# Involution on one core: the two weights groups of a block change their places in TensorE's program

## The edit

`weights(s, par, 1)`, the weights of rows 2 and 3 of block s, goes from behind the gather of row 3 of block s - 1 to between the gathers of its rows 2 and 3. `weights` of pair 0 of block s + 1 is no longer issued at the start of its own step, but one step ahead, in front of `gather_last(s, par, 1)`; the first block's stays where it was. For that `fill(s + 1, 1 - par, 1)` goes ahead of it, so that both stand between `depthwise` and the gather of row 1. The order of all other engines' programs is unchanged.

```diff
@@ -1101,13 +1101,15 @@
                         return
-                    weights(s, par, 0)
+                    if first(s, 1):
+                        weights(s, par, 0)
                     if before:
                         gather_last(s - 1, 1 - par, 2)
                         gather(s - 1, 1 - par, 2)
+                    weights(s, par, 1)
+                    if before:
                         gather_last(s - 1, 1 - par, 3)
                         gather(s - 1, 1 - par, 3)
-                    weights(s, par, 1)
                     if nxt2:
                         y_of(s + 2, par)
                     if nxt:
@@ -1116,10 +1118,10 @@
                     gather(s, par, 0)
                     if nxt:
                         depthwise(s + 1, 1 - par)
+                        fill(s + 1, 1 - par, 1)
+                        weights(s + 1, 1 - par, 0)
                     gather_last(s, par, 1)
                     gather(s, par, 1)
-                    if nxt:
-                        fill(s + 1, 1 - par, 1)
```

## The program it belongs to

```python
def involution(x, w1, b1, wd, bd, w2, b2):          # x: group-normalised
    y = einsum('oc,bchw->bohw', w1, x) + b1         # 256 -> 64 channels
    y = depthwise_conv3x3(y, wd) + bd
    w = einsum('oc,bchw->bohw', w2, y) + b2         # 64 -> 9 taps x 16 groups
    w = w.reshape(B, G, K, K, H, W)
    xp = pad(x.reshape(B, G, GC, H, W))
    for kh in range(K):
        for kw in range(K):
            out = out + xp[:, :, :, kh:kh+H, kw:kw+W] * w[:, :, kh, kw][:, :, None]
    return out

x = x + involution(_gn(x), ...)
x = x + attention(_gn(x), ...)      # softplus features, 8 heads; untouched by the change
```

## The kernel as it stood

| | |
|---|---|
| median of 3 runs | 6508.54 us (6506.11 to 6511.02) |
| the profiled execution | 6509.88 us, its span 6507.7 us |
| TensorE (PE) busy | 6107.0 us, 94% |
| VectorE (DVE) busy | 5453.0 us, 84% |
| ScalarE (ACT) busy | 4662.0 us, 72% |
| GpSimd (POOL) busy | 3236.8 us, 50% |
| granted TensorE clock | 0.987 of full speed |

### One profiled run, no edit

How to read it: one execution, slowest core, us unless ns; L and a number is a source line. 1 busy time by engine, 2 the same in 40 slices (tenths; PEclk the granted TensorE clock), 3 DMA queues, 4 the chain that set the end, 5 groups by cost and what they waited for, 6 DMA issues and landing times.

```text
span 6507.7 us, 145677 instructions
## 1 busy us (share of the span) xinstructions
PE 6107.0 (94%) x42804; PEld 5085.2 (78%) x42804; DVE 5453.0 (84%) x8356; ACT 4662.0 (72%) x9729; POOL 3236.8 (50%) x2564
## 2 busy tenths in 40 slices
PE   4999999999999999999999999899999999999999
PEld 3878778787787877878778786787877878778786
DVE  7998789887898868988689886898878988789875
ACT  3766877668776687766877669676696766967668
POOL 3970359603686036950369504794047930479304
PEclk9999999999999999999999999999999999999999
DMA  3002630027300272002720128101280012800125
GB/s 113 0 13 74 212 127 0 19 74 226 108 0 24 74 241 88 0 29 73 253 71 0 33 81 261 52 0 38 78 279 33 0 43 88 280 17 0 47 86 181
DMA packets 494902, 555.72 MB, mean 85 GB/s; under 512 B 26004, under 2 KB 291608, under 8 KB 494744
## 3 DMA queue, kind: packets, MB, share of 16 engines
q1 hardware_dynamic: 489032, 542.74, 26.2%
q10 hardware_dynamic: 5712, 11.01, 0.5%
HBM read 273.94 MB, written 268.70 MB: 83 GB/s over the span
## 4 chain that ended last, share of the span: by engine, by line
PE 67%; POOL 13%; DVE 10%; issue 5%; ACT 1%; DVEq 1%; DMA 1%; POOLq 1%; ACTq 0%; SPq 0%
PE ps L1160 14%; POOL place L393 11%; PE ps L1142 10%; PE ps L1182 10%; PE ps L1219 7%; DVE arena L782 7%; PE ps L1071 6%; PE ps L1043 6%; PE ps L1230 3%; PE ps L1150 3%; PE ps L1063 3%; POOL place L397 2%; PE ps L1022 2%; PE ps L1031 2%; DVE arena L802 1%
## 5 line engine op out<-in xcount | busy, mean ns | idle before, releaser
L782 DVE TENSOR_TENSOR arena<-ps,arena 128x512 f32<-128x512 f32 (+2 forms) x2304 | 2399.9, 1096 | 237.5 <-PE ps L1063 235.4
L393 POOL TENSOR_TENSOR place<-arena 128x768 f32<-128x768 f32 x1024 | 1868.8, 1825 | 400.7 <-DVE arena L782 380.3
L417 POOL TENSOR_TENSOR arena<-arena 128x512 f32<-128x512 f32 x512 | 641.3, 1274 | 2711.8 <-ACT arena L588 2711.8
L1160 PE MATMUL ps<-arena 128*128 128x257 f32 x4096 | 1008.8, 389 | 14.4 <-DVE arena L867 14.4
L1071 PE MATMUL ps<-turns,place 128*128 128x128 f32 x6144 | 861.9, 277 | 162.2 <-POOL place L397 152.4
L1071 PEld LDWEIGHTS ps<-turns,place 128*128 128x128 f32 x6144 | 693.5, 141 | 232.9 <-POOL place L397 232.9
L1160 PEld LDWEIGHTS ps<-arena 128*128 128x128 f32 x4096 | 735.0, 189 | 124.8 <-DVE arena L867 20.3
L397 POOL TENSOR_TENSOR place<-place,arena 128x256 f32<-128x256 f32 x1024 | 748.6, 731 | 147.1
L1142 PE MATMUL ps<-wk_parts,arena 128*128 128x256 f16 x6144 | 754.9, 273 | 3.1 <-DVE arena L852 3.1
L506 ACT ACTIVATE arena<-arena 128x512 f32<-128x512 f32 x512 | 323.8, 632 | 574.1 <-DVE arena L860 574.1
L1142 PEld LDWEIGHTS ps<-wk_parts,arena 128*128 128x128 f16 x6144 | 599.8, 98 | 144.0 <-DVE arena L852 13.2
(11 more groups left out here) (134 smaller groups left out, 10135.7 us busy)
## 6 DMA issues: line engine op xcount, KB each, us to landing
x_store<-arena SPq DMA_DIRECT2D x512, 256.0 KB, 2.3
out_dram<-X SPq DMA_DIRECT2D x256, 512.0 KB, 3.3
X<-x_in SPq DMA_DIRECT2D x235, 512.0 KB, 4.4
arena<-x_store SPq DMA_DIRECT2D x384, 256.0 KB, 3.1
place<-x_store SPq DMA_DIRECT2D x128, 256.0 KB, 3.7
arena<-x_in ACTq DMA_DIRECT2D x21, 512.0 KB, 5.1
X<-arena SPq DMA_DIRECT2D x21, 512.0 KB, 3.6
place<-wv_in SPq DMA_DIRECT2D x8, 256.0 KB, 2.8
```

The lines of the kernel that those rows point to most:

```text
L393: ins = nc.gpsimd.tensor_tensor(sums[:, r % 2, :, :], prod[:, r, 0:KW, :], prod[:, r, 2 * KW:TAPS, :], ALU.add)
L417: nc.gpsimd.tensor_tensor(q_sb[:, par, h, :], q_sb[:, par, h, :], q_act[:, par, h, :], ALU.add).then_inc(q_ready, 1)
L782: return nc.vector.tensor_tensor(taps[:, rows, kws, :].rearrange("p h k (g c) -> p h k g c", c=GC), weight[:, r % 2, rows, kws, :].unsquee ...
L1160: ins = mm(ps[:, KX_BANK + h, 0:XO], k_sb[:, par, t, h * P:(h + 1) * P], xt_sb[:, par, t, :], start=(first(u, 1) and t == 0), stop=(isinst ...
```

## On the chip

New time over old: 1.0294, so slower.

The changed kernel takes 6700.44 us (6699.63 to 6703.19) against 6509.78 us of the kernel before in the same comparison: 1.0294 times as long, 95% interval 1.0276 to 1.0311, or 191 us more. The prediction was 6590 us, slower, with 6540 to 6635; the direction came true, the size did not.

The account below looks back on a forecast made before the run. A loop through GpSimd's row 3 sum and TensorE bounds a block: 10.95 - 0.79 + 0.44 + 0.79 + 0.10 = 11.49 us. Against 11.19 us, 0.30 us more in 248 blocks, some 75 us: 6590 us, range 6540 to 6635.

Parts of the forecast that it names:

- the second weights leave the loop at a profit: TensorE: the second weights run ahead of row 3's gather while it waits for GpSimd's sum, taking 0.79 us out.
- what now stands ahead of row 1's gather lengthens GpSimd's loop: TensorE, between depthwise and row 1's gather: second fill 0.44 us, next first weights 0.79 us, about 0.1 us of waiting.
- VectorE's shorter wait is not collected: VectorE's wait of up to 0.90 us for the first weights goes away, but GpSimd's row 3 starts later instead.
- GpSimd's loop, 11.49 us forecast: Row 3's sum on GpSimd, then TensorE's work through row 1's gather, which frees the sums buffer: 11.49 us every block.
- The wait for ScalarE's copy: The first weights wait until ScalarE has moved the depthwise out, about 0.1 us behind the end of the 0.44 us fill.
- The weights: The next first weights on TensorE, between the depthwise and row 1's gather: 0.15 + 0.64 = 0.79 us added.
- such a restart: TensorE restarting behind the new wait for ScalarE's copy of the depthwise: may add a little, no size given.
- what bounds a block is a loop through two of them: Involution: of three almost unbroken engines, a loop through GpSimd's row 3 sum and TensorE bounds a block, 11.19 us on average.
- the yardstick: The block before the change, averaged from steps of 10.95 and 11.42 us: 11.19 us, against which the new loop was set.

## Review

### Why the prediction was right in its direction and too small by more than half

**The main cause.** The change issues the next block's first weights between the depthwise and row 1's gather, so that row 1's gather waits for the depthwise, for ScalarE's copy of it and for these weights. Two loops run through that gather, and both became longer than a block was before (11.26 us): one through ScalarE, 12.10 us, and one through GpSimd, 11.73 us. The longer one set the time, 6700.44 us against 6509.78 us. With the first weights put back behind the gather and the rest of the change left in, the kernel took 6424.93 us, less than the 6506.05 us of the kernel before in the same comparison.

**Right: the second weights leave the loop at a profit.** The prediction took 0.79 us out of GpSimd's loop for them, since they run while TensorE waits for row 3's sum. Moved alone they brought the kernel to 0.9852 of the time before, 6417.12 us.

**Right: what now stands ahead of row 1's gather lengthens GpSimd's loop, and VectorE's shorter wait is not collected.** The prediction's loop goes from GpSimd's sum of row 3 through TensorE to row 1's gather, which frees the sums buffer for the next row 3. VectorE's wait of up to 0.90 us for the first weights went away, and the kernel became slower all the same. With ScalarE's loop opened (its `add_mean` of rows 0 and 1 moved behind its other work) the block was 11.73 us, and the chain of waits went round GpSimd's row 3 as described. That kernel took 6630.77 us, 117 us more than before, so the forecast loop alone gives a time inside the stated range of 6540 to 6635 us; the rest of the 191 us is the loop that was not listed.

**Mis-sized: GpSimd's loop, 11.49 us forecast and 11.73 us measured.** Two terms were too small. The wait for ScalarE's copy was taken as a fill of 0.44 us and 0.10 us more; from the depthwise's end to the weights it was 0.02 + 0.48 + 0.17 = 0.67 us. The weights were taken at the 0.79 us that they need in a running stream; behind a wait they took 0.32 + 0.64 = 0.96 us. Together they are 0.30 us, of which the rest of the loop gave 0.06 us back. The prediction named such a restart, but put no time for it into the loop. The fill runs inside the wait for the copy.

**Wrong: "what bounds a block is a loop through two of them".** The prediction said that one loop through TensorE and GpSimd bounds a block, and gave ScalarE's wait for row 1's gather no place in it. That step failed: ScalarE has a loop too, and it was the longer one, 12.10 us. It begins a block's work by waiting for row 1's gather, and only after `add_mean`, a ring copy, the normalise, the squares and another `add_mean` does it make the y copy that the next depthwise waits for. That stretch, from the first `add_mean` at 2708.73 to the depthwise's start at 2715.07, is 6.34 us. Then come the depthwise, 2.90 us to the start of its copy, 0.65 us for the copy, 0.97 us of weights, 1.10 us of row 1's gather and 0.14 us to ScalarE's next `add_mean`: 12.10 us, which is the block that was measured. The depthwise itself grew as well, from 2.59 to 2.87 us, as it now begins behind a wait.

Before the change the part behind the depthwise was row 1's gather alone, and this loop had room. The timeline has the first y copy, done at 317.24 us, and the chain of waits has the depthwise 1.28 us behind it and row 1's gather right after:

```profile
316.88 0.36 ACT L454 ACTIVATE y<-ps,b_s 64x128 f32<-64x128 f32 x1
```

```profile
318.52 2.59 PE ps L1043 x12
321.11 1.09 PE ps L1071 x10
```

Listing this loop would not have given the size by itself. With the pieces of the kernel before and the prediction's own sizes for the copy and the weights it comes to about 11.5 us, an estimate: 6.31 from `add_mean` to the end of the y copy (310.93 to 317.24), 0.04 to the depthwise, 2.59 + 0.54 + 0.79 + 1.09, and 0.16 to `add_mean` again. That is a tie with GpSimd's 11.49 us. What made it 12.10 us is in the main three terms that grew behind waits: the depthwise by 0.28 us, the copy by 0.13 us and the weights by 0.17 us.

**Why one open loop proves little.** With GpSimd's row 3 freed of the sums buffer the kernel took 6694.01 us, no more than 6 us less than the changed kernel; with ScalarE's loop opened 6630.77 us, 70 us less; with both 6448.49 us, 252 us less. The loops hold the same stretch of TensorE's program, and each hides the other. The Trainium skill, page Perfetto Trace Analysis, section Optimization Strategy, says that the same gap repeating on the engine that should be saturated can mean too few buffers. GpSimd is not that engine here: it is busy for 48% of the span, TensorE for 93%. Its gap of 1.44 us ahead of row 3 ended with the gather that frees a sums buffer, but without that buffer a gap of 1.09 to 1.22 us stayed, now behind VectorE's products, and the time fell by 0.1% only.

**A small part: the yardstick.** The block before was read from image 1, 11.19 us; in the other seven images it was 11.26 us. That made the forecast loss larger, not smaller.

Not settled is what sets the block of 10.86 to 11.00 us in the faster kernels to the last tenth. With the first weights put back behind the gather the chain of waits stays in TensorE's own program, and with both loops opened it leaves it only for ScalarE's copy of the depthwise; with the second weights moved alone it still passes through VectorE and GpSimd's sums in every other block.

### What to carry to other kernels

When work is moved ahead of an operation in an in-order program, list every engine that waits for that operation, and follow each back to the same point; the block takes the longest of these loops, and a loop that has room today may be the one that binds tomorrow. Move work that is ready into a wait (the second weights), and keep work that needs another engine's answer to what was just issued out of the front of something that others wait for (the first weights). If opening the loop that you suspect changes nothing, look for a second one of about its length before you drop the theory.

### What the runs showed of the hardware

A group of matmuls that starts behind a wait costs more than its time in a running stream: the depthwise 2.87 us instead of 2.59 to 2.61, the weights 0.96 us instead of 0.79. The clock is not the reason: from 2650 to 2750 us it was granted at 1.00, its upper level of 2.4 GHz, in the kernel before and in the changed one. The Trainium skill, page PSUM — Partial Sum Buffer, section Engine vs sequencer instructions, says that a weight load may overlap matmuls in flight while matmuls themselves keep program order. The trace agrees: where the depthwise did not wait (with `add_mean` moved), its first load began at 2710.26, while the gather's matmuls ran until 2710.54. The first load of the held depthwise begins at 2715.07, after the gather's matmuls, which ended at 2714.98, and in the same moment as its own matmuls. The ends of matmuls are modelled. That the exposed load makes the whole 0.28 us fits this, but no run shows it apart.
